# A four-stage graph network on one core: eight slots in place of four in the attentions, and a reordered prologue

**Trace summary.** The page is one execution under the profiler, slowest core; times in us unless marked ns, Lnnn a source line. Parts: engine busy times, 40 slices in busy tenths (PEclk is TensorE's granted clock), DMA queues, the critical chain, the costliest instruction groups (busy, mean ns, idle before and its releaser), DMA issues.

```text
span 7307.4 us, 80105 instructions
## 1 busy us (share of the span) xinstructions
PE 4691.8 (64%) x17709; PEld 3338.2 (46%) x17709; DVE 4469.9 (61%) x11317; ACT 1213.7 (17%) x4097; POOL 5201.8 (71%) x5325
## 2 busy tenths in 40 slices
PE   4555565555555796777776655556666666666666
PEld 2333343233333343444444434335665655565655
DVE  6777667877775433555555444445666666666665
ACT  4565555000000100000000000002111112111113
POOL 4777775377777776777777777775777774777774
PEclk7777666777777898999999877777888887888887
DMA  3332222233333465555554333333333333333333
GB/s 98 57 58 54 51 51 42 78 106 106 105 101 98 103 159 141 158 158 158 157 158 118 105 105 105 105 105 85 104 104 103 103 104 84 104 104 104 104 103 78
DMA packets 499431, 753.21 MB, mean 103 GB/s; under 512 B 217890, under 2 KB 351256, under 8 KB 498712
## 3 DMA queue, kind: packets, MB, share of 16 engines
q0 software_dynamic: 236352, 604.00, 30.2%
q1 hardware_dynamic: 262616, 144.15, 7.3%
HBM read 622.95 MB, written 124.79 MB: 102 GB/s over the span
## 4 chain that ended last, share of the span: by engine, by line
PE 35%; issue 26%; POOL 15%; DMA 8%; DVE 7%; SPq 6%; ACT 2%; DVEq 1%; POOLq 0%; ACTq 0%
PE ps L301 24%; POOL rows L249 15%; PE ps L2069 5%; SPq L1502 5%; PE ps L996 4%; DMA rows<-table,slots_d 3%; DMA rows<-table3b,slots_s 2%; DMA rows<-table3a,slots_s 2%; DVE acc L289 2%; DVE msg L1442 1%; ACT msg L687 1%; ACT big L675 1%; SPq L1498 1%; DMA table2f<-big 1%; DVEq L289 0%
## 5 line engine op out<-in xcount | busy, mean ns | idle before, releaser
L289 DVE TENSOR_TENSOR acc<-acc,ps 128x257 f32 (+3 forms) x4992 | 1871.1, 375 | 1324.4 <-PE ps L301 1144.7
L301 PE MATMUL ps<-rows,onehot 128*128 128x257 f32 (+1 forms) x4992 | 1599.1, 476 | 1209.6 <-issue 1069.8
L249 POOL DMA_INDIRECT rows<-table,slots_d x1664 | 1672.7, 1005 | 639.7 <-issue 471.9
L301 PEld LDWEIGHTS ps<-rows,onehot 128*128 128x128 f32 x4992 | 1118.9, 235 | 1772.6 <-issue 1502.8
L301 PE MATMUL ps<-msg,onehot 128*128 128x136 f32 (+1 forms) x4992 | 1322.5, 428 | 543.0 <-ACT msg L687 437.3
L301 PEld LDWEIGHTS ps<-msg,onehot 128*128 128x128 f32 x4992 | 1011.9, 260 | 842.3 <-issue 601.9
L249 POOL DMA_INDIRECT rows<-table3a,slots_s x832 | 811.5, 975 | 269.8 <-issue 198.9
L249 POOL DMA_INDIRECT rows<-table3b,slots_s x832 | 808.3, 972 | 270.2 <-issue 196.5
L249 POOL DMA_INDIRECT rows<-table2b,slots_s x832 | 796.2, 957 | 269.8 <-issue 223.6
L249 POOL DMA_INDIRECT rows<-table2f,slots_d x832 | 788.2, 947 | 274.6 <-issue 201.1
L1421 DVE TENSOR_TENSOR big<-ps,rows 128x512 f32<-128x512 f32 x416 | 287.7, 692 | 742.0 <-DMA rows<-table3a,slots_s 361.6
(11 more groups left out here) (308 smaller groups left out, 4551.7 us busy)
## 6 DMA issues: line engine op xcount, KB each, us to landing
table2f<-big SPq DMA_DIRECT2D x80, 640.0 KB
table2b<-msg SPq DMA_DIRECT2D x200, 256.0 KB, 2.3
rows<-table,slots_d POOLq DMA_INDIRECT x1664
slots_d<-recs_d SPq DMA_DIRECT2D x832, 2.5 KB
rows<-table2f,slots_d POOLq DMA_INDIRECT x832
rows<-table2b,slots_s POOLq DMA_INDIRECT x832
rows<-table3a,slots_s POOLq DMA_INDIRECT x832
rows<-table3b,slots_s POOLq DMA_INDIRECT x832
```

What stands on the lines that cost most here:

```text
L249: nc.gpsimd.indirect_dma_start(out=rows[:, j, 0:width], out_offset=None, in_=table[:, :], in_offset=bass.IndirectOffsetOnAxis(ap=slots[:, ...
L289: nc.vector.tensor_tensor(acc[:, bass.ds(b * width, width)], acc[:, bass.ds(b * width, width)], ps[:, bank + k, 0:width], ALU.add).then_in ...
L301: nc.tensor.matmul(ps[:, bank + k, 0:width], onehot[:, h, k, :], rhs, start=True, stop=True).then_inc(sem(of(s, "tile_sum")), 1)
```

**Starting point.**

| what | us |
| --- | --- |
| median of three runs (range) | 7302.43 (7297.39 to 7307.34) |
| profiled execution, its own time | 7309.14 |
| its span | 7307.4 |
| GpSimd busy | 5201.8 (71%) |
| TensorE matmuls busy | 4691.8 (64%) |
| VectorE busy | 4469.9 (61%) |
| ScalarE busy | 1213.7 (17%) |
| mean granted TensorE clock | 0.812 of full |
| first gather of e0 starts | 90.8 |
| first gather of e2f starts | 2844.9 |
| gathers of e3a, first to last start | 5034.9 to 6098.6 |
| gathers of e3b, first to last start | 6166.8 to 7227.4 |

**Task.**

```python
def gt_layer(edge_index, embeds, qT, kT, vT, ln_s, ln_b):      # layer 3, twice
    rows, cols = (edge_index[0], edge_index[1])
    n, d = embeds.shape                                        # d = 128
    rowE = embeds[rows]
    colE = embeds[cols]
    q = (rowE @ qT).reshape(-1, HEAD, hd)                      # HEAD = 8, hd = 16
    k = (colE @ kT).reshape(-1, HEAD, hd)
    v = (colE @ vT).reshape(-1, HEAD, hd)
    att = jnp.clip(jnp.einsum('ehd,ehd->eh', q, k), -10.0, 10.0)
    expAtt = jnp.exp(att)
    attNorm = jax.ops.segment_sum(expAtt, rows, num_segments=n)[rows]
    att = expAtt / (attNorm + 1e-08)
    res = (att[..., None] * v).reshape(-1, d)
    agg = jax.ops.segment_sum(res, rows, num_segments=n)
    out = agg + embeds
    ...

def _L0_gnn_ref(h, adj, direction, W_forward, W_reverse, attn_forward):
    h_fwd = h @ W_forward.T
    h_rev = h @ W_reverse.T
    messages = h_fwd[src] * direction[:, 0:1] + h_rev[src] * direction[:, 1:2]
    scores = jnp.einsum('ef,hf->eh', messages, attn_forward[0])
    scores = jax.nn.leaky_relu(scores, negative_slope=0.2)
    exp_scores = jnp.exp(scores - scores.max(axis=0, keepdims=True))
    sum_exp = jax.ops.segment_sum(exp_scores, dst, num_segments=N)
    norm = exp_scores / (sum_exp[dst] + 1e-10)
    outs = [jax.ops.segment_sum(messages * norm[:, hd:hd + 1], dst, num_segments=N) for hd in range(H)]
    ...

def _typed_pass(feat, W, bias, src_idx, dst_idx, etypes, norm_per_edge, n):   # layer 2, both ways
    proj = jnp.einsum('ni,rio->rno', feat, W)
    m = proj[etypes, src_idx] + bias
    m = m * norm_per_edge[:, None]
    return segment_sum(m, dst_idx, num_segments=n)
```

**Patch.**

- Attentions: the gathered rows and the one-hots have eight slots of four tiles each. The second four lie in `big1` and in `acc` behind the sums, both free in these stages. One-hots are made four groups ahead in place of two, and GpSimd waits for the eighth group before in place of the fourth.
- Prologue: the loop over the 26 bins is unrolled, with two masks in turn. TensorE multiplies for the tiles' first records before it does so for their blocks; the ranges of the edge attributes are taken meanwhile, and the copies of the blocks come after the signal to GpSimd. `acc` is cleared by VectorE just ahead of e0 in place of GpSimd.
- Ahead of e2f: the codes are loaded before the 16 weights of the backward relations, in place of after twelve of them, and without the wait for the end of the forward projection's stores; `acc` is cleared before that wait in place of after it.

```diff
+        R3 = 2 * R
+
+        def rows_of3(n):
+
+            h = n % R3
+            if h < R:
+                return rows4[:, h, :, :]
+            first = R * G * D + (h - R) * G * 2 * D
+            return big1[:, first:first + G * 2 * D].rearrange("p (g w) -> p g w", g=G)
+
+        def onehot_of3(n):
+
+            h = n % R3
+            if h < R:
+                return onehot[:, h, :, :]
+            first = NB * W3 + (h - R) * G * P
+            return acc[:, first:first + G * P].rearrange("p (g e) -> p g e", g=G)
+
+        def gathered3(s, n):
+
+            h = n % R3
+            if h < R:
+                earlier = 16 * G * (NG // R) * turn["e3a"]
+            else:
+                earlier = codes_done(h - R) if h < R + 2 else 0
+            return earlier + 16 * G * (NG // R3 * ATTENTIONS.index(s) + n // R3 + 1)
+
+        def landed3(n):
+
+            h = n % R3
+            return sem(f"rows_ready{h}" if h < R else f"codes_or_rows{h - R}" if h < R + 2 else f"rows_behind{h - R - 2}")
+
+        def gather_values(pool, s, table):
+
+            for n in range(NG):
+                after(pool, "att_res", NG * ATTENTIONS.index(s) + n - R3 + 1 if n >= R3 else 0)
+                pool.nop(nofuse=True)
+                for k in range(G):
+                    at = (n * G + k) * KS
+                    nc.gpsimd.indirect_dma_start(
+                        out=rows_of3(n)[:, k, 0:2 * D], out_offset=None, in_=table[:, :],
+                        in_offset=bass.IndirectOffsetOnAxis(ap=ss_i[:, at:at + 1], axis=0),
+                    ).then_inc(landed3(n), 16)
+
...
-        def rows_weighted(pool, s):
-            return lambda n, h: after(pool, "att_res", NG * ATTENTIONS.index(s) + n - R + 1 if n >= R else 0)
+        def one_hot3(dve, s, n):
+
+            after(dve, "tile_sum", tiles0[s] + G * (n - R3 + 1) if n >= R3 else 0)
+            loc = slots_s[:, n * G * KS:(n + 1) * G * KS].rearrange("p (t w) -> p t w", w=KS)[:, :, 2:3]
+            nc.vector.tensor_tensor(onehot_of3(n), bc(here[s].unsqueeze(1), [P, G, P]),
+                                    bc(loc, [P, G, P]), ALU.is_equal).then_inc(sem("tile_onehot"), 1)
 
         def one_hot(dve, s, slots, words, n, h):
 
...
         def count_bin(dve, b):
 
-            kbf, mask, scan, rank = scratch_gd
-            nc.vector.tensor_scalar(mask, kbf, iota[:, bass.ds(b, 1)], 0.0, ALU.is_equal, ALU.add,
-                                    accum_out=cnt[:, bass.ds(b, 1)]).then_inc(sem("gd_count"), 1)
-            dve.wait_ge(sem("gd_count"), b + 1)
+            kbf, *_ = scratch_gd
+            mask = scratch_gd[1 + b % 2]
+            after(dve, "gd_count", b - 1)
+            nc.vector.tensor_scalar(mask, kbf, iota[:, b:b + 1], 0.0, ALU.is_equal, ALU.add,
+                                    accum_out=cnt[:, b:b + 1]).then_inc(sem("gd_count"), 1)
 
         def rank_bin(dve, b, steps):
 
...
-            dve.wait_ge(sem("sort_blocks"), 1)
+        def blocks_of_tiles(dve, link):
+
+            dve.wait_ge(sem("sort_blocks"), 2)
             for half in range(2):
                 part = slice(half * (T // 2), (half + 1) * (T // 2))
                 link(nc.vector.tensor_copy(block_d[0:1, part], ps[0:1, 4 + half, 0:T // 2]))
...
+                last = nc.tensor.matmul(ps[0:1, 6 + half, 0:T // 2], tend[0:NB - 1, 2:3],
+                                        tile_ge[0:NB - 1, half * (T // 2):(half + 1) * (T // 2)], start=True, stop=True)
+            last.then_inc(sem("sort_blocks"), 1)
+            for half in range(2):
+                last = nc.tensor.matmul(ps[:, 4 + half, 0:T // 2], ones[0:NB - 1, :],
+                                        tile_ge[0:NB - 1, half * (T // 2):(half + 1) * (T // 2)], start=True, stop=True)
             last.then_inc(sem("sort_blocks"), 1)
 
         KEY_BIT = 24
...
+        def codes_done(h):
+            return 16 * sum(min(BATCH, NCH + NSG - n * BATCH) for n in range(h, NBATCH, 2))
 
         def codes_placed(eng):
             for h in range(2):
-                done = sum(min(BATCH, NCH + NSG - n * BATCH) for n in range(h, NBATCH, 2))
-                eng.wait_ge(sem(f"gs_placed{h}"), 16 * done)
+                eng.wait_ge(sem(f"codes_or_rows{h}"), codes_done(h))
 
         ALL_MAX = {"ranges": 1, "bound": 2, "top": 3}
 
...
-                    last = nc.tensor.transpose(ps[:, h % 2, k * P:(k + 1) * P], onehot[:, h, k, :], ident[:, :])
+                    last = nc.tensor.transpose(ps[:, h % 2, k * P:(k + 1) * P], onehot_of3(n)[:, k, :], ident[:, :])
...
             def sums(n, h):
                 after(pe, "att_res", start + n + 1)
                 for k in range(G):
-                    sum_tile(pe, s, n, h, k, 4, G, W3, res3[:, h, k, :])
+                    after(pe, "tile_added", tiles0[s] + n * G + k - G + 1)
+                    nc.tensor.matmul(ps[:, 4 + k, 0:W3], onehot_of3(n)[:, k, :], res3[:, h, k, :],
+                                     start=True, stop=True).then_inc(sem("tile_sum"), 1)
 
...
-                after(dve, f"rows_ready{h}", gathered(s, n, h))
+                dve.wait_ge(landed3(n), gathered3(s, n))
                 nc.vector.tensor_tensor(qk3[:, h, :, :], ps[:, 2 + h % 2, :].rearrange("p (g d) -> p g d", d=D),
-                                        rows4[:, h, :, 0:D], ALU.mult).then_inc(sem("att_qk"), 1)
+                                        rows_of3(n)[:, :, 0:D], ALU.mult).then_inc(sem("att_qk"), 1)
...
-                if left > 2:
-                    after(dve, "tile_sum", tiles0[s] + G * (n - R + 3))
-                    one_hot(dve, s, slots_s, KS, n + 2, (h + 2) % R)
+                if n + R < NG:
+                    one_hot3(dve, s, n + R)
...
-            one_hot(dve, s, slots_s, KS, 0, 0)
-            one_hot(dve, s, slots_s, KS, 1, 1)
+            for n in range(R):
+                one_hot3(dve, s, n)
...
+                codes_placed(sp)
+                tiles = codes.rearrange("r w -> (r w)")[0:T * P].rearrange("(t p) -> t p", p=P)
+                full_t = T // P * P
+                weight(codes_t[:, 0:T // P, :], tiles[0:full_t, :].rearrange("(k t) p -> t k p", t=P), "codes_loaded")
+                weight(codes_t[0:T - full_t, T // P, :], tiles[full_t:T, :], "codes_loaded")
                 sp.wait_ge(sem("pf_done"), 1)
                 weight(bias[:, 1, :], bias_b.rearrange("(a n) -> a n", a=1).partition_broadcast(P), "pb_loaded")
                 rk_b = rel_b.rearrange("r (k p) c -> k p r c", p=P)
                 for q in range(PAIRS):
-                    if q == 12 // 2:
-                        codes_placed(sp)
-                        tiles = codes.rearrange("r w -> (r w)")[0:T * P].rearrange("(t p) -> t p", p=P)
-                        full_t = T // P * P
-                        weight(codes_t[:, 0:T // P, :], tiles[0:full_t, :].rearrange("(k t) p -> t k p", t=P), "codes_loaded")
-                        weight(codes_t[0:T - full_t, T // P, :], tiles[full_t:T, :], "codes_loaded")
...
-            pool.wait_ge(sem("gd_done"), 1)
-            pool.memset(acc[:, :], 0.0).then_inc(sem("acc_clear"), 1)
...
-                gather_loop(pool, "e3a", table3[0], 2 * D, ss_i, KS, 0, rows_weighted(pool, "e3a"))
+                gather_values(pool, "e3a", table3[0])
...
-            with dve.Fori(0, BINS) as b:
+            for b in range(BINS):
                 count_bin(dve, b)
+            dve.wait_ge(sem("gd_count"), BINS)
             dve.wait_ge(sem("gs_filled"), 16)
             link(nc.vector.tensor_copy(iota_t, iota_t_i))
             sort_tiles(dve, link)
 
+            both = attr_sb.rearrange("p (f w) -> p w f", w=2)
+            link(nc.vector.tensor_reduce(small[:, 0:2], both, AX.X, ALU.max))
+            link(nc.vector.tensor_reduce(small[:, 2:4], both, AX.X, ALU.min))
+            dve.sem_inc(sem("attr_ranged"), 1)
+            dve.wait_ge(sem("sort_blocks"), 1)
             link(nc.vector.tensor_copy(unsorted[:, 0:1], ps[0:1, 0, FALLS:FALLS + 1]))
             link(nc.vector.tensor_scalar(in_order[:, 0:1], ps[0:1, 0, FALLS:FALLS + 1], 0.0, None, ALU.is_equal))
-            first_f = tile_ge[0:1, :]
+            first_f = rows[0:1, :, :].rearrange("p a b -> p (a b)")[:, 2 * EC:2 * EC + T]
             for half in range(2):
                 link(nc.vector.tensor_scalar(first_f[:, half * (T // 2):(half + 1) * (T // 2)], ps[0:1, 6 + half, 0:T // 2],
                                              float(-OFF), in_order[:, 0:1], ALU.add, ALU.mult))
             link(nc.vector.scalar_tensor_tensor(first_f, iota_t[0:1, :], float(P), first_f, ALU.mult, ALU.add))
             link(nc.vector.tensor_scalar(tile_first, first_f, float(OFF), None, ALU.add))
             dve.sem_inc(sem("gd_known"), 1)
+            blocks_of_tiles(dve, link)
...
-            dve.sem_inc(sem("gd_done"), 1)
-
-            both = attr_sb.rearrange("p (f w) -> p w f", w=2)
-            link(nc.vector.tensor_reduce(small[:, 0:2], both, AX.X, ALU.max))
```

(32 more changed lines are left out.)

**Effect.** The edit saved 0.51% of the run time.

The changed kernel takes 7263.51 us (median of 6 runs, 7257.08 to 7270.73) against 7299.91 us for the kernel before in the same comparison (7294.07 to 7307.34). The ratio is 0.9949, 95% interval 0.9936 to 0.9962: 0.51% faster, 28 to 47 us. The profiled execution has a span of 7268.9 us, 38.5 us less than before.

What follows compares the result with a forecast made beforehand. GpSimd, issuing gathers, was taken to bound the edge stages. The prologue's 14 us, the codes' 14 us at e2f and 0 from eight slots sum to 28 us less: 7274 us, range 7257 to 7290 us.

Steps and rivals of the forecast that it cites:

- 14 + 14 + 0: Whole kernel: 14 us off the first gather, 14 us at the start of e2f, 0 from eight slots; 28 us less.
- Eight slots in the attentions are worth about nothing: Attentions: GpSimd never truly waits for a slot, so eight slots with earlier one-hots give about 0.
- The prologue gives 14 us: Prologue: unrolled counts, earlier first records and GpSimd's removed clear take 14 us off the first gather at 90.8 us.
- The 26 counts: Prologue: unrolled, the counts start about every 1.18 us in place of 1.49, 8 us less.
- The new order of the records: Prologue: first records before blocks halves VectorE's 6.46 us wait and puts four copies behind the signal, 5 us less.
- The move of the clear to VectorE: Prologue: GpSimd's 5.60 us clear leaves the path, but records would land near 88.6 us, so only 1 to 2 us.
- The codes give 14 us: Start of e2f: codes loaded first arrive about 14 us earlier; 3 us of GpSimd's 17.10 us stall stay.
- the queue: Start of e2f: codes queue behind 12.49 us of weight issues, so GpSimd fills four slots and stands 17.10 us.
- The way to the slower side: Attentions: VectorE's new timing lengthens a second gather by 0.14 us in 416 groups, 58 us more: 7332 us; slower 0.04.
- The hoped-for good side: Attentions: gathers already lengthened to 1.03 to 1.14 us may partly vanish, some 24 us in each attention.

Runs made afterwards that it cites:

- e2f: Not a run: the kernel's forward relational stage; its 17th gather, the first that needs a slot back, started at 2881.8 us before and 2847.6 us after.
- e1: Not a run: the kernel's mean layer, an edge stage; its last gather started at 2426.1 us before and 2404.5 us after.

**Why the prediction was right, and where its steps were not.**

The main cause of the gain is that GpSimd stands still for less time at the starts of two stages. In the profiled executions its first gather came 15.5 us earlier, and at the start of the forward relational stage, e2f, it came 10.8 us sooner from the last scatter of the edge codes to the first gather that needs a slot back. GpSimd's gathers pace the edge stages, 0.95 us each and 0.3 us between them, so an earlier gather is an earlier end. The prologue's part alone made the kernel 0.20% faster (0.10 to 0.30%), the codes' part alone 0.21% (0.12 to 0.31%), the attentions' part alone 0.08% (0.17% faster to 0.02% slower). Together that is 0.49%, and the whole change measured 0.51% (0.38 to 0.64%): within these intervals the parts add up. By plain medians they come to 43 us, 0.59%, which the interval also holds.

- **The time.** Forecast were 28 us less, 14 + 14 + 0; measured were 36 us less by the medians (28 to 47 by the interval). The mechanism was right, and the sum is at the low edge of the interval.
- **Eight slots in the attentions are worth about nothing: right.** The prediction read the gaps of GpSimd that VectorE's weighting ends (0.305 us) beside those that nothing ends (0.305 us) and took both for issue time. With eight slots the gaps that VectorE ends are there as often and as long (365 of 0.3 us, before 364). With the attentions' part alone the kernel took 7307.48 us against 7312.82, and each attention 1059.0 and 1057.8 us, where unchanged code took 1054.7 to 1063.7 us. With one gather of four left out in both attentions, and four slots, each fell from about 1062 to 819 and 814 us and GpSimd still waited for no slot. Whether eight slots are worth 2 or 3 us an attention stays open.
- **The prologue gives 14 us: right, with one term reached another way and one that is nothing.** The first gather moved from 90.8 to 75.3 us; counted from the start of the first count, which itself varied by 1.7 us between executions, it came 14.0 to 14.7 us sooner than in the four kernels with the old prologue. The 26 counts were to start every 1.18 us once unrolled, 8 us less. They start every 0.97 us, so the last of them starts 13.0 us sooner after the first, but VectorE then waits 5.35 us in place of 1.48 us for TensorE, which is still at the first dense stage. With the unrolled counts alone 8.5 to 9.2 us arrived at the first gather: the size was right although both the step and the wait were not forecast. The new order of the records was put at 5 us and measured 5.1. The move of the clear to VectorE was put at 1 to 2 us; with the prologue's part alone it took 53.41 us from the first count to the first gather, and with the clear put back on GpSimd 53.40 us, so it gave nothing. The prediction let the records land 4.5 us after they were asked for, with no run that shows it; in all eight profiled executions the first gather started 6.3 to 6.7 us after the records were asked for, whichever engine cleared. Each of these is a single profiled execution.
- **The codes give 14 us: close, by errors that nearly cancel.** The prediction priced only the queue: with 12.49 us of weight issues gone, the codes were to arrive about 14 us earlier and 3 us of the stall to stay. It left out that a load of scattered data waits until the scatters have landed. In the place of those weights the load would be issued some 5 us after the last scatter; it was issued 8.9 us after it with the codes' part alone, and 10.4 us in the full change, where the projection's stores ended at the same time. In return the data were in use 8.0 and 4.3 us after that, not 9.3 to 12.4 us as with the old order. The codes are turned 14.6 to 16.9 us after the last scatter in place of 26.8 to 33.1. With the codes' part alone 9.2 us of the stall stayed, not 3, of which 4.3 us come from an earlier start of the stage. In the full change none of it stayed, but GpSimd stood 9.5 us in place of 4.6 ahead of the stage's first gather, until the projection's stores had landed: the next limit there is the stores, and not the codes. From the last scatter to the first gather that needs a slot back, the two kernels with the new order took 30.3 and 31.6 us, the six with the old order 42.9 us in the mean: 12 us less.
- **The rest, 8 us.** Of the 38.5 us between the two profiled executions, 26.3 lie at the two starts. The largest of the other pieces are 6.1 us in the score attention and the mean layer, e0 and e1, between first and last gather, and 3.8 and 0.7 us in the attentions. In e0 GpSimd's 832 gathers were busy 863.7 us in place of 870.2, and in the attentions all 1664 were 4.7 us shorter; none of this is shown to be the change's. The forecast had no term for them, so it came within 8 us of the medians with the starts alone. From the first gather of e0 to the last of e1 the profiled kernels, all with the same code in that stretch, took 2325 to 2349 us, so 6 us there are inside the spread.
- **The way to the slower side did not come.** A second gather of each group was to be lengthened by 0.14 us, 58 us in all. The attentions' gathers have the same median to 0.001 us and a mean of 0.972 us in place of 0.975, with 283 of 1664 over 1.0 us in place of 262; the two attentions took 1059.9 us each from first to last gather in place of 1063.7 and 1060.6. The hoped-for good side, that the lengthened gathers vanish, did not come either. Gathers can be longer: with one gather of four left out a gather took 1.009 us on average in place of 0.973, while VectorE was busy 86% of the time in place of 66%. That the one causes the other was not tried.

**What to carry to other kernels.**

Before more buffers are given to a producer, compare its gaps that a consumer's release ends with its gaps that nothing ends: where both have the same length, the release is no wait and the buffers will earn nothing. The gain then lies at the starts of stages, where the producer stands still for something small behind something large in a queue, as 0.4 MB of codes behind 12 weights here. Where one such wait goes, look at what bounds the stage next: here the stores that the first gather waits for. A load that is moved forward moves only as far as what it depends on: look for when the data are written, not when the last write is started. When steps of a microsecond are compared between single executions, count from a common point inside the kernel and not from its start.

**What the runs showed of the hardware.**

- A VectorE instruction of 128 x 2 elements took 5.58 us when it started beside GpSimd's 5.60 us clear, and ended with it; without that clear the same instruction took 0.17 us. In the kernel before it took 3.98 us for the same reason, and the clear had started 1.6 us ahead. The Trainium skill, page "SBUF — State Buffer", section "Who interferes with whom", says that VectorE and GpSimd share a pair of ports, and that where VectorE runs in a two-port mode, which this kind of instruction can enter, the one which comes second is blocked for the whole instruction of the other. By that rule the small instruction waits for the end of the clear, and the trace agrees, to 0.02 us. That the instruction was in that mode the trace does not show. Moving the clear to VectorE removes this wait, but it gave the first gather nothing (53.41 us from the first count against 53.40).
- The scatters of the codes landed far later than gathers here. The fourth gather of e0's first group started at 79.24 us and VectorE used the group at 81.87, 2.6 us later. The last scatter of the codes held back a load for 8.9 us, while GpSimd itself was free after 0.97 us. What holds scatters so long, their own writes or the traffic ahead of them, was not tried.
- The same code from the first gather of e0 to the last of e1 took 2325 to 2349 us in eight profiled executions, on more than one chip. Nearly all of that spread is the length of GpSimd's 832 gathers in e0: they were busy 858.5 us in the shortest execution and 883.6 us in the longest, and what is left of the stretch without them is the same to 3 us in all eight. What lengthens them was not tried.
- The same count over 128 x 806 elements, 1.05 us long, started every 1.49 us in a loop with a wait at its end, and every 0.97 us unrolled, with two masks in turn and the wait two counts back. Loop and wait were not tried apart.
